# Token attention rebuilt around one projection per batch, operand rows spread by DMA, and two heads per score tile

### Which function is being tuned?

```python
B, N, C, H = 4, 512, 256, 16               # hd = C // H = 16
kv_in = concatenate([x, gt], axis=1)       # gt = layernorm(general_token @ W_proj + b_proj)
qkv = (kv_in @ W_qkv + b_qkv).reshape(B, N + 1, 3, H, hd)
q, k, v = transpose(qkv, (2, 0, 3, 1, 4))
attn = softmax(einsum('bhqd,bhkd->bhqk', q, k) * hd ** -0.5)
out = einsum('bhqk,bhkd->bhqd', attn, v).reshape(B, N + 1, C) @ W_proj + b_proj
h = out
h = h + relative_attention(layernorm(h))
h = h + experts(layernorm(h))              # all 32 experts are computed for all tokens, then weighted
```

### What does the change do?

Each batch now projects q and k once: four matmul groups of 128 plain columns (eight heads each, q or k). ScalarE adds the bias, GpSimd splits the result into a high and a low part, and SyncE stores both to DRAM and loads them back row by row into the places of the operand, one batch ahead and into the second of two buffers. A pair's two heads stand in rows 0 to 63 and 64 to 127, and a score tile holds both, by one matmul from each half; the zeroed copy of k is gone. PSUM tiles are twice as wide and three instead of six. The maxima are turned by one transpose for a group of four heads, split by VectorE, stored to DRAM and loaded into the operand rows; row scores run 34 steps ahead of the key scores (a step is one tile of key scores, two heads by 260 columns). VectorE's work on q, k and v goes to ScalarE, GpSimd and SyncE. The loop over batches is written out. The padded length goes from 516 to 520, a chunk of tokens from 103 to 104, and with it a block of tokens in the experts (`BLKP`) from 412 to 416 columns. The bias of v is folded into that of the output projection. `whi_r` of the experts moves into memory of `h0`.

The core of the diff:

```diff
...
-LP = 516
+LP = 520
...
-RING = 6
+RING = 3
...
+        q_op = [sb(f"q_op{i}", [128, PAIRS, LP], F32R) for i in range(2)]
+        k_op = [sb(f"k_op{i}", [128, PAIRS, LP], F32R) for i in range(2)]
+        full = sb("full", [128, 2, LP])
+        split = sb("split", [128, 2, 2, LP], F32R)
+        vaug = [sb(f"vaug{i}", [CH, NCH, H, 2 * HD]) for i in range(2)]
...
+        parts_dram = nc.dram_tensor("a_parts", [4, 128, 2, LP], F32).ap()
+        rows_dram = nc.dram_tensor("a_rows", [2, 2, 2 * 2 * NCH, CH], F32).ap()
+        ring = [ctx.enter_context(nc.psum_tensor(f"a_ring{i}", [128, 2, 512], F32)) for i in range(RING)]
...
+        STEPS = 4 * 20
+        LEAD = 34
+        LAG = 4
+        def unit_of(n):
+            b, r = n // STEPS, n % STEPS
+            i = r % 20
+            return b, r // 20, i // 4, i // 2 % 2, i % 2
+        def jobs_at(n):
+            b, r = n // STEPS, n % STEPS
+            at = []
+            G = n // 20
+            if n % 20 == 8 and G + 1 < 4 * B:
+                at.append(("X", G + 1, 0))
+            if n % 20 == 7 and G > 0:
+                at.append(("S", G - 1, 0))
+            if b > 0 and r in (10, 11):
+                at.append(("C", b - 1, r - 10))
+            if b > 0 and r in (13, 14, 15):
+                at.append(("O", b - 1, r - 13))
+            if b + 1 < B and r in (16, 18, 36, 38):
+                at.append(("P", b + 1, (16, 18, 36, 38).index(r)))
+            if b + 1 < B and r in (50, 52, 54):
+                at.append(("V", b + 1, (r - 50) // 2))
+            return at
+        END = B * STEPS
+        ORDER = [("P", 0, j) for j in range(2)]
+        ORDER += [("M", m, 0) for m in range(20)]
+        ORDER += [("P", 0, j) for j in (2, 3)] + [("V", 0, i) for i in range(3)] + [("X", 0, 0)]
+        ORDER += [("M", m, 0) for m in range(20, LEAD)]
+        for n in range(END):
+            ORDER.append(("T", n, 0))
+            if n + LEAD < END:
+                ORDER.append(("M", n + LEAD, 0))
+            ORDER += jobs_at(n)
+        ORDER += [("S", 4 * B - 1, 0)] + [("C", B - 1, i) for i in range(2)] + [("O", B - 1, i) for i in range(3)]
+        AT = {u: i for i, u in enumerate(ORDER)}
+        BY_DVE = ("M", "X", "S", "O")
...
+                def spread_parts(b, t):
+                    for j in (2 * t, 2 * t + 1):
+                        sp.wait_ge(part_split, 4 * b + j + 1)
+                        if b > 0:
+                            sp.wait_ge(op_loaded[j], 96 * b)
+                        sp.dma_start(parts_dram[j], f32(split[:, j % 2])).then_inc(part_stored[j % 2], 16)
+                    if b >= 2:
+                        last = STEPS * (b - 2) + 40 * t + 39
+                        full_wait(sp, ("T", last, 0))
+                    for j in (2 * t, 2 * t + 1):
+                        sp.wait_ge(part_stored[j % 2], 16 * (2 * b + t + 1))
+                        op = (q_op, k_op)[j % 2][b % 2]
+                        order = ((0, 0, 1), (0, 1, 0))[j % 2]
+                        src = parts_dram[j].rearrange("(p e d) h n -> e h d p n", p=4, e=2)
+                        for e in range(2):
+                            for s, low in enumerate(order):
+                                r0 = 64 * e + HD * s
+                                sp.dma_start(f32(op[r0:r0 + HD, 4 * t:4 * t + 4, :]),
+                                             src[e, low]).then_inc(op_loaded[j], 16)
+                def spread_rows(G):
+                    b, grp = G // 4, G % 4
+                    sp.wait_ge(rows_ready, G + 1)
+                    if G >= 2:
+                        sp.wait_ge(rows_loaded, 32 * (G - 1))
+                    sp.dma_start(rows_dram[G % 2].rearrange("h p n -> p h n"), f32(mrow[:])).then_inc(rows_stored, 16)
+                    if b >= 2:
+                        full_wait(sp, ("T", STEPS * (b - 2) + 20 * grp + 19, 0))
+                    sp.wait_ge(rows_stored, 16 * (G + 1))
+                    src = rows_dram[G % 2].rearrange("h (e p c) n -> e h p (c n)", e=2, p=2)
+                    for e in range(2):
+                        r0 = 64 * e + 3 * HD
+                        sp.dma_start(f32(q_op[b % 2][r0:r0 + 2, 2 * grp:2 * grp + 2, :]),
+                                     src[e]).then_inc(rows_loaded, 16)
...
+                spread_parts(0, 1)
+                spread_rows(0)
+                for G in range(4 * B - 1):
+                    b, grp = G // 4, G % 4
+                    spread_rows(G + 1)
+                    if grp == 0 and b + 1 < B:
+                        spread_parts(b + 1, 0)
+                    if grp == 1 and b + 1 < B:
+                        spread_parts(b + 1, 1)
...
+                def split_part(b, j):
+                    n = 4 * b + j
+                    consumed(pool, ("P", b, j))
+                    if n >= 2:
+                        pool.wait_ge(part_stored[n % 2], 16 * (n // 2))
+                    nc.gpsimd.tensor_copy(split[:, n % 2, 0, :], full[:, n % 2, :]).then_inc(part_high, 1)
+                    pool.wait_ge(part_high, n + 1)
+                    nc.gpsimd.tensor_tensor(split[:, n % 2, 1, :], full[:, n % 2, :], f32(split[:, n % 2, 0, :]),
+                                            ALU.subtract).then_inc(part_split, 1)
...
+                def project(b, j):
+                    u = ("P", b, j)
+                    c0 = (j % 2) * C + (j // 2) * 128
+                    pe.wait_ge(x_high, b + 1)
+                    pe.wait_ge(x_low, b + 1)
                     fill_wait(pe, u)
+                    for half in range(2):
+                        m = split_matmul(nc, tile_of(u)[:, half, 0:HALF],
+                                         [(whi[:, k, c0:c0 + 128], wlo[:, k, c0:c0 + 128]) for k in range(KC)],
+                                         [(xhi[:, k, span(half)], xlo[:, k, span(half)]) for k in range(KC)])
+                    m.then_inc(filled, 1)
...
+                def row_scores(m_):
+                    u = ("M", m_, 0)
+                    b, grp, c, half, pl = unit_of(m_)
+                    if m_ % 40 == 0:
+                        for j in (grp, grp + 1):
+                            pe.wait_ge(op_loaded[j], 96 * (b + 1))
                     fill_wait(pe, u)
+                    for e in range(2):
+                        rows = slice(64 * e, 64 * e + 3 * HD)
+                        m = nc.tensor.matmul(tile_of(u)[0:CH, e, 0:HALF],
+                                             q_op[b % 2][rows, 2 * grp + pl, c * CH:c * CH + CH],
+                                             k_op[b % 2][rows, 2 * grp + pl, span(half)], start=True, stop=True)
+                    m.then_inc(filled, 1)
...
+                def turn_max(G):
+                    u = ("X", G, 0)
+                    pe.wait_ge(max_done, G + 1)
                     fill_wait(pe, u)
+                    nc.tensor.transpose(tile_of(u)[0:2 * 2 * NCH, 0, 0:CH], mx1[:],
+                                        ident[0:CH, 0:CH]).then_inc(filled, 1)
...
+                def key_scores(n):
+                    u = ("T", n, 0)
+                    b, grp, c, half, pl = unit_of(n)
+                    if n % 20 == 0:
+                        pe.wait_ge(rows_loaded, 32 * (n // 20 + 1))
+                    fill_wait(pe, u)
+                    for e in range(2):
+                        rows = slice(64 * e, 64 * e + 3 * HD + 2)
+                        m = nc.tensor.matmul(tile_of(u)[0:KSIZE[c], e, 0:HALF],
+                                             k_op[b % 2][rows, 2 * grp + pl, c * CH:c * CH + KSIZE[c]],
+                                             q_op[b % 2][rows, 2 * grp + pl, span(half)], start=True, stop=True)
+                    m.then_inc(filled, 1)
...
+                def weigh_values(b, grp, c, half):
+                    G = 4 * b + grp
+                    if grp == 0 and c == 0 and half == 0:
+                        consumed(pe, ("V", b, 2))
+                    if c == 0 and half == 0 and G > 0:
+                        pe.wait_ge(o_copied, G)
+                    consumed(pe, ("T", 20 * G + 4 * c + 2 * half + 1, 0))
+                    for j in range(4):
+                        m = nc.tensor.matmul(ps_o[32 * j:32 * j + 32, half, 0:HALF],
+                                             vaug[b % 2][0:KSIZE[c], c, 4 * grp + j, :],
+                                             probs[0:KSIZE[c], weigh_index(G, c, half) % 4, j, :],
+                                             start=c == 0, stop=c == NCH - 1)
+                    m.then_inc(weighed, 1)
...
+                for n in range(END):
+                    key_scores(n)
+                    if (w := weigh_at(n)) is not None:
+                        weigh_values(*w)
+                    if n + LEAD < END:
+                        row_scores(n + LEAD)
+                    jobs(n)
...
+                def exponentials(n):
+                    u = ("T", n, 0)
+                    b, grp, c, half, pl = unit_of(n)
```

(228 more changed lines are left out.)

480 lines of the change are left out of this document (137 added, 343 removed).

### What does the profiler show before the change?

The page is one execution under the profiler, slowest core; times in us unless marked ns, Lnnn a source line. Parts: engine busy times, 40 slices in busy tenths (PEclk is TensorE's granted clock), DMA queues, the critical chain, the costliest instruction groups (busy, mean ns, idle before and its releaser), DMA issues. The chain is left out here.

```text
span 1525.0 us, 24562 instructions
## 1 busy us (share of the span) xinstructions
PE 1351.0 (89%) x8966; PEld 1096.6 (72%) x8966; DVE 929.9 (61%) x2044; ACT 595.3 (39%) x1347; POOL 166.2 (11%) x75
## 2 busy tenths in 40 slices
PE   4998999989998985888558899999999999999998
PEld 4776776677676763555338788787878787887887
DVE  5878677567776764499967444544454445444544
ACT  2455455445664654354454322222222222222222
POOL 2000000000000003445314200001010101001000
PEclk9899998699999997888769999999999999999999
DMA  5000000000000000000002100101010100000000
GB/s 186 2 2 2 2 2 2 1 2 2 2 2 1 2 2 26 0 1 0 0 19 100 78 0 0 41 0 42 0 42 0 42 0 1 0 1 0 0 23 33
DMA packets 5322, 25.01 MB, mean 16 GB/s; under 512 B 815, under 2 KB 2479, under 8 KB 4017
## 3 DMA queue, kind: packets, MB, share of 16 engines
q1 hardware_dynamic: 5232, 23.81, 4.4%
HBM read 21.70 MB, written 2.11 MB: 16 GB/s over the span
## 5 line engine op out<-in xcount | busy, mean ns | idle before, releaser
L1450 ACT ACTIVATE e_sg<-e_g 128x412 f32<-128x412 f32 x170 | 87.4, 514 | 525.4 <-PE e_w L1375 504.2
L551 DVE TENSOR_REDUCE a_mx<-a_ring 103x1 f32<-103x258 f32 (+1 forms) x640 | 239.0, 421 | 74.4 <-PE a_ring L273 72.7
L460 ACT ACTIVATE a_probs<-a_ring 103x258 f32<-103x258 f32 (+1 forms) x640 | 209.2, 383 | 125.8 <-PE a_ring L300 124.0
L1499 DVE TENSOR_TENSOR e_su<-e_sg,e_u 128x412 f32<-128x412 f32 x160 | 93.1, 582 | 221.9 <-ACT e_sg L1450 221.1
L300 PE MATMUL a_ring<-a_q_op,a_k_op 128*103 128x258 f32 (+1 forms) x640 | 163.8, 337 | 4.3 <-DVE a_mx L551 2.6
L66 PE MATMUL e_y<-e_hh,e_wh 128*128 128x412 f32 x340 | 137.5, 405 | 33.7 <-DVE e_hl L1612 31.2
L273 PE MATMUL a_ring<-a_k_op,a_q_op 128*103 128x258 f32 (+1 forms) x640 | 146.3, 315 | 23.8 <-DVE a_k_op L544 12.5
L300 PEld LDWEIGHTS a_ring<-a_q_op,a_k_op 128*103 128x103 f32 (+1 forms) x640 | 93.0, 181 | 61.6 <-issue 53.8
L309 PE MATMUL a_ps_o<-a_probs,a_vaug 103*32 103x128 f32 (+3 forms) x2560 | 130.4, 295 | 0.0
L273 PEld LDWEIGHTS a_ring<-a_k_op,a_q_op 128*103 128x103 f32 (+1 forms) x640 | 104.9, 186 | 33.7 <-issue 24.3
L1509 DVE TENSOR_TENSOR y<-y,e_y 128x412 f32 (+1 forms) x90 | 48.5, 580 | 131.8 <-PE e_y L66 131.7
(11 more groups left out here) (235 smaller groups left out, 2436.0 us busy)
## 6 DMA issues: line engine op xcount, KB each, us to landing
e_stage<-in_w_exp SPq DMA_DIRECT2D x8, 1536.0 KB, 6.2
out<-y SPq DMA_DIRECT2D x5, 412.0 KB, 2.9
early<-in_w_qk SPq DMA_DIRECT2D x2, 1024.0 KB, 8.8
early<-in_early SPq DMA_DIRECT2D x1, 1871.0 KB, 7.5
a_x<-in_xt SPq DMA_DIRECT2D x1, 1548.0 KB, 13.7
early<-in_sel SPq DMA_DIRECT2D x1, 1024.0 KB, 9.9
shared_w<-in_w_exp SPq DMA_DIRECT2D x1, 768.0 KB, 5.9
a_x<-in_xt SPq DMA_DIRECT2D x1, 516.0 KB, 10.7
```

What stands on the lines that cost most here:

```text
L460: nc.scalar.activation(probs[0:sz, i % 8, span(half)], u.tile[0:sz, 0:HALF], ACT.Exp, scale=SCALE).then_inc(freed[u.slot], 1)
L551: nc.vector.tensor_reduce(mx[0:sz, i % 4, i // 4, half:half + 1], u.tile[0:sz, 0:HALF], AX_X, ALU.max).then_inc(freed[u.slot], 1)
L1450: nc.scalar.activation(sg[:, slot, :], ps[slot][0][:, 0:BLKP], ACT.Silu).then_inc(silu_done, 1)
L1499: V.tensor_tensor(su[:, slot, :], sg[:, slot, :], ps[slot][1][:, 0:BLKP], ALU.mult).then_inc(mul_done, 1)
```

### What were the times without the change?

| What | Value |
|---|---|
| median of three runs | 1526.74 us (1525.35 to 1535.09) |
| the profiled execution: span | 1525.0 us |
| TensorE busy over the span | 1351.0 us (89%) |
| VectorE, ScalarE, GpSimd busy | 929.9, 595.3, 166.2 us |
| last write of token attention to `h` begins | 590.0 us |
| TensorE busy in 100 to 180 us, in 420 to 500 us | 72.08 of 80, 73.55 of 80 us |
| VectorE busy in the same stretches | 61.23, 56.58 us |
| ScalarE busy in the same stretches | 47.42, 40.67 us |
| one exponential of 103x258 on ScalarE | 383 ns |

### What happened to the run time?

The edit cost 2.5% of the run time.

The kernel became slower: 1564.36 us (median of four runs, 1562.0 to 1565.43) against 1526.05 us (four runs, 1517.4 to 1535.09), a ratio of 1.0248, with a 95% interval of 1.0203 to 1.0294. The profiled execution has a span of 1560.2 us, 35.2 us more than before.

A forecast was written before the change was run, and what follows sets the result against it. Token attention was taken to be bound by TensorE's fixed order. The terms summed as 1527 - 72 - 37 - 40 + 35 + 40 + 6 = 1459 us, leaned lower to 1445 us, with 1375 to 1520 in 8 of 10 cases.

The forecast's parts named there:

- the price of a step: In token attention, a step takes 0.85 to 0.9 us, with 20 steps a group; 320 steps give 40 us less.
- DMA waits: After the prologue, the maxima's small transfers stand behind spreading in SyncE's order: 7 us of waiting, six times, 40 us more.
- The strongest way to slower: Three PSUM tiles: steps wait for ScalarE and VectorE, 1.35 us each, 112 us more, about 1,610 us; any slowdown over 1%: 0.08.
- The terms named for a group of the kernel before: Four heads, about 32 us on TensorE: 20 rounds of 1.00 us, 48 projection matmuls 0.125 us apart, 2.42 us turning maxima.
- the projections of q and k: In token attention, 12 of 48 projection matmuls a group remain: 4.5 us less a group, 72 us over 16 groups.
- the turning of the maxima: In token attention's groups, one transpose replaces the turning, which took 2.42 us a group: some 37 us less.
- The prologue: Before the first key scores, two trips of spreading half a batch and one of the maxima: 35 us more.
- The wider blocks of the experts: In the experts, blocks of 416 columns instead of 412 add some 6 us.

### Why was the prediction wrong?

The prediction was 1445 us, 1375 to 1520, at 87% faster. It came out 2.5% slower, at 1564 us. The main cause is TensorE's granted clock in token attention: 0.61 of full speed from 120 to 520 us, where it was 0.94 before, because the score matmuls now span 48 or 50 of the array's 128 rows. Letting the score matmuls span all 128 rows in the changed kernel, with nothing else rebuilt (it then adds up the scores of two heads, so this is a test of time alone), brought the clock to 0.91 and the time to 1492.9 us, 2.3% under the kernel before. Letting those of the kernel before span only 64 rows brought its clock down to 0.64 and its time up to 1720.4 us (one run).

**The step that failed** is the price of a step, the score work of one tile of two heads with its share of the weighting, where the kernel before had a round: "0.85 to 0.9 us, because the two matmuls in separate halves of the rows overlap somewhat", 40 us gained over 320 steps. The overlap was even full, a pair 0.12 us after another at full clock. But the sum took every duration at the clock of the kernel before. At half clock, where the changed kernel mostly ran, a step took 2.84 / 2 = 1.42 us where a round had taken 1.00: the pair ran in the time of one matmul, at half speed, so that the pairing gained nothing on TensorE, and weighting, projections and transposes beside it ran at half speed too. That the granted clock could depend on the form of the matmuls was not weighed at all.

The size of it: at full clock two steps took 2.13 us in the same execution. With only the two levels, a mean of 0.61 means half clock in 78% of the time, which is 73% of the steps, so the clock cost about 320 x 0.73 x (2.84 - 2.13) / 2 = 83 us in the steps, an estimate. Without it the kernel would have taken about 1480 us, inside the range. A smaller error is in the same term: at full clock a step is 1.07 us, not 0.85 to 0.9, since TensorE waits about 0.5 us in every two steps for VectorE to free a tile of the ring of three. Over 320 steps that is some 60 us, so a time inside the range would have been luck in part: 40 us put down for DMA waits that did not come would have covered most of it.

**The strongest way to slower** was named for another reason, steps of 1.35 us by waits for ScalarE and VectorE in turn. The step was nearly that long, and waits are a part of it: when the maxima and exponentials read a quarter of their columns, a step at half clock took 1.21 us instead of 1.42, and the kernel 1492.8 us (one run). But the clock stayed at 0.65, so the waits are not what lowers it. Either remedy, full height or fewer waits, gives some 71 us; the prediction had weighed the waits and not the clock. Nor is it idle time of TensorE as such: with half-height matmuls added in the gaps it was busy for 94%, and the clock was 0.66.

On this the Trainium skill, page "TensorE: Matmul & The Clock Gate", section "Part 1: The HAM clock gate", says that a monitor sets the clock by how busy TensorE has been. The traces do not agree if busy is read as the share of time that matmul records fill: at full clock two steps took 2.28 us with a gap of 0.32 us where half-height matmuls had been added, and 2.27 us with a gap of 0.31 us where the scores had full height; over 120 to 520 us the first of these kernels was granted 0.66 and the second 0.91.

Nor does the time that changes of height cost explain the loss: in a stretch at 0.50 a round of the kernel before took 1.70 us with its 128-row scores, and 1.70 us with 64-row scores. That stretch (258 to 292 us) also shows that full-height rounds do not bring the clock back every time. What stays open is whether the clock went by the part of the array in use or by the half-height form itself; the runs changed both together. Open as well is why the clock fell to 0.55 when a full-height matmul was put ahead of each pair of half-height ones (1825.8 us).

**The other terms.** The terms named for a group of the kernel before (20, 6 and 2.4 us) add up to 28.4 of its 32 us; the rest was not accounted for. That the projections of q and k would be 192 matmuls instead of 768, and the turning of the maxima one transpose a group, was read rightly; at half clock the gain was spent on the steps. The prologue was put at 35 us more and became 25.1 us. The waits for DMA spreading were put at 40 us and were nothing after the first step; the stores of 520 KB landed in 3.0 us and the loads of 130 KB in 4.9 to 8.2 us, well inside the lead of a batch (medians). The wider blocks of the experts were put at 6 us; all that follows token attention became 10.1 us longer.

### What carries over to other kernels?

Before trading a full-height matmul for two half-height ones side by side, price the new order at both levels of TensorE's clock: durations read at 2.4 GHz hold only if the new work is granted that clock too. Read the granted clock of the stretch first when a change that removes matmuls makes nothing faster, and test the height of the operands by itself; rows that multiply zeros can earn their keep. Compare busy shares only at the same clock, since half clock stretches the records (a score pair's from 0.28 to 0.42 us here) and fills the gaps. Nor should matmuls of different heights alternate one by one: each change of height cost more than the matmul.

### What did the runs show of the hardware that was not expected?

- Zero rows kept the clock up most of the time. The same sums over 128 rows (half of them zeros in k) ran at 0.94, over 64 rows at 0.64, with TensorE's records busy for 92% and 94% of the stretch. At the same half clock a round took 1.70 us with either.
- Half clock can last although records fill the time: with half-height matmuls in the gaps the clock was 0.50 from 196 to 252 us, with records in 54.59 of 56 us, and it rose after 128-row matmuls back to back.
- Two matmuls in rows 0 to 47 and 64 to 111 run fully side by side: 0.12 us a pair at full clock, 0.22 us at half clock, the same as one 128-row matmul of 260 columns.
- Changing the height from one matmul to the next costs 0.30 us from start to start at full clock, where 0.12 us is usual, and 0.47 against 0.22 us at half clock. The Trainium skill, page "TensorEngine Tiling (Array Packing)", section "Key Properties", says that changing the tiling mode drains TensorE; the dearer starts fit that, though no run shows the drain itself.
